# A graph network kernel: router rows in a ring of four batches, and the first gather pass waiting by quarters of a batch

### Which function is being tuned?

```python
edge_index = jnp.stack([src, dst])                     # 100000 edges, and one loop per node
x = x + _L0_gnn_ref(_layernorm(x), edge_index, ...)    # gcn: out[dst] += h[src] * norm
x = x + _L0_ffn_ref(_layernorm(x), ...)                # 32 experts, the best one for each node
x = x + _L1_gnn_ref(_layernorm(x), ..., src, dst)      # gat, two layers: softmax over the edges of a node
x = x + _L1_ffn_ref(_layernorm(x), ...)                # router: gat with 4 heads x 4 experts over 131072 other
                                                       # edges, then 4 experts mixed by the two best scores

# one softmax layer; the router does it with 4 heads
e = leaky_relu(a_src[src] + a_dst[dst])
ee = exp(e - segment_max(e, dst)[dst])
alpha = ee / segment_sum(ee, dst)[dst]
out = segment_sum(h[src] * alpha, dst)
```

### What was edited?

The number of buffers of rows (RING) and the number of parts of a batch that have a semaphore of their own (PARTED) are now set by pass. The router pass gets four buffers for two. The gcn pass keeps two, but each batch has four semaphores, and TensorE waits at every eighth chunk for the gathers of the next eight, behind the side step of that chunk, where it waited at the batch's start for all 32. The gat passes keep their buffers and waits. The pairs (it, s) of the code become a batch number b, with s as b % 2.

```diff
+    B, RING, PARTED = {"gcn": (32, 2, 4), "gat": (32, 2, 1), "router": (32, 4, 1)}[kind]
...
-        rows = m.sbuf("rows", [P, 2, B, W])
+        rows = m.sbuf("rows", [P, RING, B, W])
...
-        gathered = [m.sem(f"gathered{i}") for i in (0, 1)]
+        gathered = [m.sem(f"gathered{i}") for i in range(RING * PARTED)]
...
                 for c in range(n_chunks):
-                    slot, s = c % (2 * B), c // B % 2
+                    slot = c % (RING * B)
                     if c % RQ == 0:
                         pool.wait_ge(summed, c + RQ)
                         pool.nop()
                     at = c + c0
-                    pool.indirect_dma_start(rows[:, s, slot % B, :], None, row_ap,
-                                            bass.IndirectOffsetOnAxis(g.src[:, at:at + 1], 0)).then_inc(gathered[s], 16)
+                    pool.indirect_dma_start(rows[:, slot // B, slot % B, :], None, row_ap,
+                                            bass.IndirectOffsetOnAxis(g.src[:, at:at + 1], 0)).then_inc(gathered[slot * PARTED // B], 16)
...
-                def scores_by_column(it, s):
-
-                    dve.wait_ge(gathered[s], (it + 1) * (16 * B))
+                def scores_by_column(b):
+
+                    dve.wait_ge(gathered[b % RING], (b // RING + 1) * (16 * B))
...
-                        dve.wait_ge(summed, c + 2 * B + 1 - SLOTS)
+                        dve.wait_ge(summed, c + RING * B + 1 - SLOTS)
...
-                pe.nop().then_inc(summed, 2 * B)
+                pe.nop().then_inc(summed, RING * B)
...
-                    if not soft:
-                        pe.wait_ge(gathered[s], (it + 1) * (16 * B))
...
                         c = b * B + j
                         if side:
                             side.tensor(pe, c)
+                        if not soft and j % (B // PARTED) == 0:
+                            pe.wait_ge(gathered[c % (RING * B) * PARTED // B], (b // RING + 1) * (16 * B // PARTED))
```

More of the change, by code:

```diff
@@ L826, in gather_pass, with after @@
         PD = 4 if kind == "router" else 3
-        def after(it, s):
-            return (it, 1) if s == 0 else (it + 1, 0)
+        def after(b):
+            return b + 1
         def batches(first, body):
@@ L835, in batches @@
             for b in range(nb):
-                body(b // 2, b % 2, b == nb - 1)
+                body(b, b == nb - 1)
         with nc.Block() as block:
@@ L903, in ap, with maxima @@
                     return t[:, bass.ds(b, 1), :].rearrange("q b e -> q (b e)")
-                def scores_by_column(it, s):
-                    dve.wait_ge(gathered[s], (it + 1) * (16 * B))
+                def scores_by_column(b):
+                    dve.wait_ge(gathered[b % RING], (b // RING + 1) * (16 * B))
                     for k in (0, 1):
-                        last = dve.tensor_copy(els[:, k, :].rearrange("p (j h) -> p j h", h=H), rows[:, s, :, score + k * H:score + (k + 1) * H])
+                        last = dve.tensor_copy(els[:, k, :].rearrange("p (j h) -> p j h", h=H), rows[:, b % RING, :, score + k * H:score + (k + 1) * H])
                     last.then_inc(d2p, 1)
                 el, er = g.bank[4][0:HP, 0:P], g.bank[4][0:HP, P:2 * P]
-                def maxima(it, s):
-                    b = it * 2 + s
+                def maxima(b):
                     dve.wait_ge(p2d, b * 4 + 1)
@@ L923, in maxima, with carried @@
                     dve.tensor_tensor_scan(top[:, ::-1], ap(low_back, b), fwd[0:HP, 0, ::-1], LOW, ALU.add, ALU.max)
-                def carried(it, s):
-                    b = it * 2 + s
+                def carried(b):
                     dve.wait_ge(p2d, b * 4 + 2)
@@ L940, in carried, with exponents @@
                     dve.tensor_copy(state[:, :, 0, :], state[:, :, B, :])
-                def exponents(it, s):
-                    b = it * 2 + s
+                def exponents(b):
                     dve.wait_ge(p2d, b * 4 + 3)
@@ L958, in exponents, with carried_factors, weights, payload @@
                     dve.tensor_tensor(diff[:, :], zl[:, 0, :], zl[:, 1, :], ALU.subtract).then_inc(d2a, 1)
-                def carried_factors(it, s):
-                    dve.wait_ge(exped, it * 2 + s + 1)
+                def carried_factors(b):
+                    dve.wait_ge(exped, b + 1)
                     dve.tensor_scalar(spread[0:HP, :], g.select[kind][0:HP, 0:ROWS], wrow[0:HP, P:P + 1], None, ALU.mult).then_inc(d2p, 1)
-                def weights(it, s):
-                    b = it * 2 + s
+                def weights(b):
                     if soft:
                         dve.wait_ge(p2d, b * 4 + 4)
-                        dve.tensor_copy(wcol[:, s, :], g.bank[6][:, 0:HP])
-                        dve.tensor_copy(keep[0:ROWS, s, :], g.bank[6][0:ROWS, 128:128 + B])
-                    else:
-                        dve.tensor_copy(keep[:, s, :], g.keep[:, bass.ds(b * B + c0, B)])
-                    dve.tensor_copy(rel[:, s, :], g.rel[:, bass.ds(b * B + c0, B)])
+                        dve.tensor_copy(wcol[:, b % 2, :], g.bank[6][:, 0:HP])
+                        dve.tensor_copy(keep[0:ROWS, b % 2, :], g.bank[6][0:ROWS, 128:128 + B])
+                    else:
+                        dve.tensor_copy(keep[:, b % 2, :], g.keep[:, bass.ds(b * B + c0, B)])
+                    dve.tensor_copy(rel[:, b % 2, :], g.rel[:, bass.ds(b * B + c0, B)])
                     dve.drain()
-                def payload(it, s):
-                    w4 = wcol[:, s, :].rearrange("p (j h) -> p j h", h=H)
+                def payload(b):
+                    w4 = wcol[:, b % 2, :].rearrange("p (j h) -> p j h", h=H)
                     dve.tensor_tensor(pay[:, :, 0:HEADS * NE].rearrange("p j (h x) -> p j h x", h=H),
-                                      rows[:, s, :, 0:HEADS * NE].rearrange("p j (h x) -> p j h x", h=H),
+                                      rows[:, b % RING, :, 0:HEADS * NE].rearrange("p j (h x) -> p j h x", h=H),
                                       w4.unsqueeze(3).broadcast_to([P, B, H, NE]), ALU.mult)
@@ L982, in payload, with second_part, third_part @@
                     dve.drain()
-                    dve.tensor_copy(pay3[:, s, :, 0, :], pay[:, :, :])
-                def second_part(it, s):
+                    dve.tensor_copy(pay3[:, b % 2, :, 0, :], pay[:, :, :])
+                def second_part(b):
                     dve.drain()
-                    dve.tensor_tensor(pay3[:, s, :, 1, :], pay[:, :, :], pay3[:, s, :, 0, :], ALU.subtract)
+                    dve.tensor_tensor(pay3[:, b % 2, :, 1, :], pay[:, :, :], pay3[:, b % 2, :, 0, :], ALU.subtract)
                     dve.drain()
-                    dve.tensor_tensor(part[:, :, :], pay3[:, s, :, 0, :], pay3[:, s, :, 1, :], ALU.add)
-                def third_part(it, s):
+                    dve.tensor_tensor(part[:, :, :], pay3[:, b % 2, :, 0, :], pay3[:, b % 2, :, 1, :], ALU.add)
+                def third_part(b):
                     dve.drain()
-                    dve.tensor_tensor(pay3[:, s, :, 2, :], pay[:, :, :], part[:, :, :], ALU.subtract).then_inc(ready, 1)
+                    dve.tensor_tensor(pay3[:, b % 2, :, 2, :], pay[:, :, :], part[:, :, :], ALU.subtract).then_inc(ready, 1)
                 steps = {}
@@ L1008, in first @@
                     for j in sorted(steps):
-                        steps[j](0, 0)
+                        steps[j](0)
                 starts = WindowStarts(dve, g)
@@ L1029, in expert_out, with body @@
                                       b2[:, e:e + 1, :].broadcast_to([P, 2, D]), ALU.add).then_inc(mine_ready, 1)
-                def body(it, s, last):
+                def body(b, last):
                     for j in range(B):
                         if not last and j in steps:
-                            steps[j](*after(it, s))
-                        c = (it * 2 + s) * B + j
+                            steps[j](after(b))
+                        c = b * B + j
                         if side:
@@ L1040, in body @@
                             expert_out(k - 1)
-                        dve.wait_ge(summed, c + 2 * B + 1 - SLOTS)
+                        dve.wait_ge(summed, c + RING * B + 1 - SLOTS)
                         if kind == "gat":
-                            dve.tensor_scalar(onehot[:, j % SLOTS, :], g.iota[:, :], rel[:, s, j:j + 1], wcol[:, s, j:j + 1], ALU.is_equal, ALU.mult).then_inc(oh, 1)
+                            dve.tensor_scalar(onehot[:, j % SLOTS, :], g.iota[:, :], rel[:, b % 2, j:j + 1], wcol[:, b % 2, j:j + 1], ALU.is_equal, ALU.mult).then_inc(oh, 1)
                         else:
-                            dve.tensor_scalar(onehot[:, j % SLOTS, :], g.iota_low[:, :] if kind == "router" else g.iota[:, :], rel[:, s, j:j + 1], None, ALU.is_equal).then_inc(oh, 1)
```

(38 more changed lines are left out.)

### What did one profiled run look like?

One profiled execution on the slowest core, in us unless ns is written; L12 is line 12 of the kernel. 1 busy time (PEld: TensorE's weight loads), 2 busy tenths in 40 slices (PEclk: granted clock), 3 DMA queues, 4 the chain that ended last, 5 costly groups with the idle time before them and its releaser, 6 DMA issues. The chain is left out here.

```text
span 6306.7 us, 90526 instructions
## 1 busy us (share of the span) xinstructions
PE 3755.6 (60%) x20816; PEld 3096.5 (49%) x20882; DVE 3352.2 (53%) x12574; ACT 2352.8 (37%) x8631; POOL 3671.4 (58%) x3888
## 2 busy tenths in 40 slices
PE   4663444444536377777755777776437777777751
PEld 2342333333435366666645666666425555555540
DVE  8834555556724344444453444445645555555568
ACT  4452222232113244444433444444214444444441
POOL 2007777776144577777717777773057777777720
PEclk9985555555668688888877888887568888888885
DMA  2022222211235344444314444442321111111125
GB/s 75 3 63 57 52 52 51 52 51 47 70 116 168 93 107 108 108 107 107 101 61 107 107 107 107 107 107 74 103 60 34 34 35 31 34 35 32 34 84 181
DMA packets 323830, 482.65 MB, mean 77 GB/s; under 512 B 75760, under 2 KB 248144, under 8 KB 322810
## 3 DMA queue, kind: packets, MB, share of 16 engines
q0 software_dynamic: 146016, 302.49, 19.8%
q1 hardware_dynamic: 177307, 174.58, 8.7%
HBM read 379.66 MB, written 97.14 MB: 76 GB/s over the span
## 5 line engine op out<-in xcount | busy, mean ns | idle before, releaser
L849 POOL DMA_INDIRECT gat_rows<-table_gat,g_src_of x1664 | 1578.9, 949 | 719.2 <-issue 482.2
L849 POOL DMA_INDIRECT router_rows<-table_router,g_src_of x1088 | 1052.1, 967 | 673.7 <-issue 312.3
L1206 ACT ACTIVATE g_acc<-bank 128x381 f32 (+2 forms) x3584 | 1337.4, 373 | 76.9 <-issue 4.3
L1147 PE MATMUL bank<-gat_onehot,gat_rows 128*128 128x128 f32 x6656 | 1225.4, 313 | 188.3 <-DVE gat_onehot L1043 148.1
L1147 PEld LDWEIGHTS bank<-gat_onehot,gat_rows 128*128 128x128 f32 x6656 | 1015.1, 219 | 273.1 <-DVE gat_onehot L1043 205.7
L849 POOL DMA_INDIRECT gcn_rows<-table_gcn,g_src_of x832 | 826.9, 994 | 253.5 <-issue 245.2
L1147 PE MATMUL bank<-gcn_onehot,gcn_rows 128*128 128x128 f32 x1664 | 431.5, 427 | 611.3 <-DMA gcn_rows<-table_gcn,g_src_of 361.9
L1149 PE MATMUL bank<-gat_onehot,g_ones 128*128 128x128 f32 x3328 | 718.5, 302 | 0.0
L1147 PEld LDWEIGHTS bank<-gcn_onehot,gcn_rows 128*128 128x128 f32 x1664 | 355.8, 305 | 687.3 <-DMA gcn_rows<-table_gcn,g_src_of 368.4
L1204 ACT ACTIVATE gat_first_col<-bank 128x3 f32<-128x3 f32 x1664 | 283.9, 171 | 1070.8 <-PE bank L1149 836.7
L1043 DVE TENSOR_SCALAR gat_onehot<-g_iota,gat_rel_now,gat_wcol 128x128 f32<-128x128 f32 x1664 | 579.9, 353 | 5.6 <-PE bank L1149 0.8
(11 more groups left out here) (449 smaller groups left out, 5368.6 us busy)
## 6 DMA issues: line engine op xcount, KB each, us to landing
gat_rows<-table_gat,g_src_of POOLq DMA_INDIRECT x1664
expert_out<-router_mine SPq DMA_DIRECT2D x100, 256.0 KB
mix_outs<-expert_out SPq DMA_DIRECT2D x28, 896.0 KB, 11.0
router_rows<-table_router,g_src_of POOLq DMA_INDIRECT x1088
gcn_rows<-table_gcn,g_src_of POOLq DMA_INDIRECT x832
table_gat<-project_gat_trow SPq DMA_DIRECT2D x14, 910.0 KB, 4.2
tokens_in<-sort_blank SPq DMA_DIRECT2D x10, 1024.0 KB
g_acc<-tokens_in SPq DMA_DIRECT2D x40, 256.0 KB, 2.8
```

Source lines behind the costliest of these rows:

```text
L849: pool.indirect_dma_start(rows[:, s, slot % B, :], None, row_ap, bass.IndirectOffsetOnAxis(g.src[:, at:at + 1], 0)).then_inc(gathered[s], 16)
L1147: last = nc.tensor.matmul(out[:, k * P:(k + 1) * P], rows[:, s, j, k * P:(k + 1) * P], onehot[:, j % SLOTS, :], start=True, stop=True)
L1206: act.activation(acc[0:ROWS, 0:blocks, bass.ds(at + 1, P - 1)], src[:, :, 1:P], ACT.Copy).then_inc(moved, 1)
```

### How fast was the old version?

| what | before |
|---|---|
| median of three runs | 6310.07 us |
| the profiled execution | 6308.48 us |
| its span in the profile | 6306.7 us |
| PE, DVE, ACT, POOL busy | 60%, 53%, 37%, 58% of the span |
| gcn pass, first to last gather issued | 475.3 to 1554.5 us |
| router pass, first to last gather issued | 4609.3 to 6053.6 us |
| gathers issued in 100 us: gcn pass, router pass | 77 to 79; 73 to 79 |

### What did the forecast say?

It took the gcn pass as bound by GpSimd's issue of gathers and the router pass by its consumers. 6310 - 21 (gcn end) - 5 (router wait) = 6284 us, 8 times in 10 between 6274 and 6297.

### Did it help?

The edit hardly moved the run time (-0.32%).

| | before | after |
|---|---|---|
| median | 6310.9 us (6299.97 to 6315.12, 6 runs) | 6289.96 us (6283.81 to 6294.25, 6 runs) |
| ratio, 95% interval | | 0.9968 [0.9958, 0.9978] |
| span of the profiled execution | 6306.7 us | 6290.8 us |

The account below looks back on a forecast made before the run.

Parts of the forecast that it names:

- The gcn pass is bound by GpSimd's issue of gathers.: Gcn pass: 832 gathers span 1079.2 us, 41.6 us a batch; a batch is used up faster than it is fetched.
- Nearly all of those 361.9 us: Gcn pass: TensorE's 361.9 us idle in 23 waits for rows return as shorter waits of the same sum.
- 8 remain. I price them by share, 7 us, which leaves 21 us saved.: End of gcn pass: eight chunks left after the last rows land cost 7 of 28.05 us, saving 21 us.
- With quarters 24 of its 32 chunks, and their steps of the sort, are done by then: Gcn pass's last batch: 24 of 32 chunks and their sort steps are finished when its last rows land.
- the sort's steps use the slack of the batches ahead: Gcn pass: the sort's steps fit into slack of the batches ahead; no separate size given.
- With four buffers GpSimd runs ahead and this wait goes: 5 us.: Router pass: the score copies' second wait for rows, put at the last batch, vanishes with four buffers, saving 5 us.
- The sum.: Whole kernel: 6310 us less 21 (gcn pass's end) less 5 (router wait) gives 6284 us; gat passes unchanged.
- The way to a slower kernel,: Router pass: GpSimd, no longer held back 80.8 us, disturbs VectorE's one-hots; 40 us back gives 6329 us.

### Why was the prediction right in its time, and where its steps missed?

**The main cause.** The kernel became 21 us faster because TensorE no longer holds back the last batches of the gcn pass (32 gathers each) until all 32 of their gathers have landed, above all the fourth from the end. The last matmul of the pass starts 7.3 us behind the issue of the last gather for 32.2 us before, 24.9 us less, while the gathers themselves take 1079.1 us for 1079.2. Of the 24.9 us, 3.6 come from the wait's new place behind the sort step of its chunk: so much was there also when TensorE waited for whole batches in that place. With the quarters alone, and the router's ring of two put back, the kernel was 25.7 us faster (6284.13 for 6309.84 us, ratio 0.9957 [0.9944, 0.9971]); with the ring of four alone it took 6308.11 us (0.9995 [0.9986, 1.0004]).

**"The gcn pass is bound by GpSimd's issue of gathers."** Right up to its end: eight profiles have 1077.7 to 1083.1 us from the first gather to the last, whatever TensorE waits for. That a batch is used up in less time than its gathers take holds for the pass as a whole and not for each batch: one, the second from the end, takes 45 us when no gather holds it, where its gathers take 41.6.

**"Nearly all of those 361.9 us" (TensorE's waits for whole batches of rows) "come back as shorter waits of the same sum."** Right in effect, wrong as a reading of one row. TensorE's wait for rows in the pass grew to 615.0 us, and its wait for one-hots fell from 240.3 to 39.5 us. Here are the two rows before and then after (idle us in all, times, longest):

```profile
PE bank L1147 <- DMA gcn_rows<-table_gcn,g_src_of: 361.9, 23, 49.0
...
PE bank L1147 <- DVE gcn_onehot L1045: 240.3, 215, 3.1
```

```profile
PE bank L1143 <- DMA gcn_rows<-table_gcn,g_src_of: 615.0, 102, 18.8
...
PE bank L1143 <- DVE gcn_onehot L1042: 39.5, 38, 2.5
```

The sums are 602 and 655 us. With the 37.1 us that before the sort's products waited for gathers (33.5 and 3.6) it is 639 for 655. TensorE follows the gathers closely now, so its one-hots are ready in most cases and the rows are what it waits for.

**"8 remain. I price them by share, 7 us, which leaves 21 us saved."** The 8 are the chunks (128 edges each) left of the last batch when its last rows land, and 7 us is their share of the 28.05 us that the whole batch took from there to its last matmul. The term was mis-sized: the sort's steps of the last batch lie in its first chunks and the one-hots of the last eight are ready, so that these took 3.47 us, from 1559.77 on. The part saved was 24.9 us, not 21.

**"With quarters 24 of its 32 chunks, and their steps of the sort, are done by then" and "the sort's steps use the slack of the batches ahead".** The outcome was right, and the reason is narrower than I put it, for I had the end of the pass depend on the last batch. With quarters in the last batch only, nothing was won (6313.1 us, 1.0005 [0.9996, 1.0015]), and with quarters in the last three nothing either (6310.22 us, 0.9999 [0.999, 1.0009]). With the last four it was 18.8 us (6290.6 us, 0.9966 [0.9954, 0.9978]). The last four batches of the pass take 39, 39, 45 and 28 us when no gather holds them, by VectorE's work on the sort (its two main steps take 1.22 us each there, for 0.69 in the batch ahead), in a pass where the gathers of a batch take 41.6 us. There is next to no slack in the last three to catch up; they end early only if the fourth from the end starts early. Before, it waited 16.7 us for its 32 gathers. The small slack could be read from the row that the prediction itself used: the last batch's work at 1558.65 had an idle time of 3.57 us ahead of it, so it could not have begun more than that earlier by waits of its own.

**"With four buffers GpSimd runs ahead and this wait goes: 5 us."** The wait is the second of two of the score copies for rows in the router pass, which I had put at the pass's last batch. This step failed. GpSimd did run ahead (its waits for places fell from 80.8 to 12.2 us), but the wait of 5 us was not where I put it. These are the first three pairs of score copies of the router pass in the kernel after; the kernel before has the same two waits, 40.52 and 5.12 us:

```profile
4631.26 0.36 DVE L910 COPY router_els<-router_rows 128x128 f32<-128x128 f32 x2 [40.61 <-DMA router_rows<-table_router,g_src_of]
4672.65 0.39 DVE L910 COPY router_els<-router_rows 128x128 f32<-128x128 f32 x2 [5.11 <-DMA router_rows<-table_router,g_src_of]
4715.14 0.35 DVE L910 COPY router_els<-router_rows 128x128 f32<-128x128 f32 x2
```

It is the second batch of the pass, where the ring of two is not full yet, so more buffers can't help. The last copies started 3.6 us after the last gather's issue, and I read that as a wait; the timeline has none in front of them, they follow VectorE's work without a gap. A row of "45.6, 2" says how often and how long, not where: the place had to be looked up in the timeline. The profile of the full change repeated on the chip has the pass at 1464.9 us, for 1465.5 before.

**The sum.** I said 6284 us for 6310: 21 and 5 us. The gcn pass gave 24.9 and the router nothing. The first measured median was 6289.96 us and the second 6287.69 us, 21 and 22 us below the kernel before as measured beside them. That the forecast of 26 us comes near the 24.9 of the trace is luck: two errors of 4 and 5 us nearly cancelled. The 3 to 4 us between 24.9 and the measured 21 to 22 have no cause that was shown. In the first profile of the kernel after, the span fell by 15.9 us only: 25.0 in the gcn pass, less 1.3 ahead of it, 4.0 in the gat passes, 3.1 in the router pass and 0.7 between the passes. A second profile of the same code has 0.2 us more than before in the gat passes and 0.6 less in the router pass. With the quarters alone the kernel's time fell by 25.7 us, so a cost of the larger ring of a few us beside the quarters is neither shown nor excluded by the times.

**The way to a slower kernel,** GpSimd disturbing VectorE when it is no longer held back in the router pass, wasn't seen: with the ring of four alone the router pass took 1465.2 us, for 1465.5 before.

### What carries over to other kernels?

Where a producer sets the pace, as GpSimd's gathers did here, finer waits can save no more than what is still to do after its last delivery (32.2 us here), and the total of the consumer's waits doesn't tell it: beside 361.9 us of waits stood a gain of 25. Whether the consumer can use earlier starts near the end depends on the length of its last work items against the producer's pace; follow them back until one has real slack, as the fourth from the end had here with 16.7 us. And before a wait is priced in which two places of the kernel could stand, look up in the timeline where it is: two waits that "must be" the first and the last batch were the first and the second.

### What did the runs show that I had not expected?

A wait that is placed ahead of work that doesn't need it costs, whatever the total of the waits: with whole-batch waits kept and only moved behind the sort step of the batch's first chunk, the last matmul came 3.6 us sooner behind the last gather (28.6 for 32.2 us) while TensorE's waits for rows were no shorter in sum (404.5 for 399.0 us), though the kernel's time, measured together with the ring of four, didn't show it (0.9995 [0.9986, 1.0004]).

A wait of an engine is not idle time of the engine that feeds it. Three waits of TensorE for rows, 14.8 us together, were worth 2.5 to 6.1 us by the trace when the last three batches of the gcn pass waited by quarters (the 6.1 with the moved wait), since about 2 us of idle time stay at two of the three places anyway and VectorE works ahead while TensorE waits (16 matmuls in one piece of 3.87 us after the wait).

Identical code in one profiled execution each differed by up to 4.7 us in the gat passes (2276.7 to 2281.4 us) and 5.4 us in the gathers of the gcn pass (1077.7 to 1083.1 us), so a stage's gain of under 5 us should not be read from one pair of profiles; the distance between the last gather and the last matmul repeated within 0.2 us in the three kernels that wait by quarters in every batch.
